# Cross-attention and feed-forward in one kernel: a new order of the work inside a slot, with keys made three units ahead

## The chip, the cores and the metric

The kernel runs on one core of one Trainium2 chip. The metric is the device time of one launch in microseconds (us). Inputs are laid out by the host (the context is handed over transposed); no arithmetic is done there.

## The reference

Four batches of 256 rows of 128 features attend to 512 context rows of 96 features with 16 heads of 64, and a feed-forward block follows. Everything is float32.

```python
h = layernorm(x)
q, k, v = h @ Wq, ctx @ Wk, ctx @ Wv                  # 16 heads of 64
attn = softmax(q @ k.T * 64 ** -0.5) @ v
x = x + attn @ Wo + bo
t = layernorm(x)                                       # the block's input
y = t + relu(t @ w1 + b1) @ w2 + b2                    # only expert 0 counts
out = x + layernorm(y) * gamma + beta
```

## The kernel before, in words

The work is cut into 32 units: unit u is batch u // 8 and pair of heads p = u % 8. Two heads of 64 fill 128 partitions. Five programs, one for each engine, are written out by hand and meet only at semaphores; each engine takes its own instructions in order, so a wait holds all that stands behind it.

A **slot** u is one turn of the loop over units. In it TensorE (PE) does, in this order: transposes of the first query tile of unit u's probabilities (L666, called T0 here), scores of unit u+1 (L654, S: twelve matmuls of 64 rows and 512 columns, run in pairs), transposes of the second query tile (T1), a piece of the values (VP: 128 context rows by 512 columns, kept for a later unit), the keys of unit u+2 (PK, into the bank ptr_hi), the product of unit u-1's probabilities with the values (PV, L679, into pv_bank), and the queries of unit u+2 (PQ, into proj_bank). VP, PK and PQ are three matmuls each (L615 to L617), since numbers are split into a high and a low half so that the fast fp32r format can be used. Some slots also do work of the batch before (fb) in pv_bank behind PV: the output projection at p = 1 and 2 (L685, one query tile in each, eight matmuls), the hidden layer at p = 4 and 5 (L700), the second layer at p = 6 (L708); the transposes of t stand in slot p = 4 in ptr_lo.

VectorE (DVE) takes in a slot: the copy of the upper transposes out of ptr_hi (L487), the negated row maxima of the four score tiles of unit u+1 (L478, one bank each), the reciprocals of the sums (L483), the low half of the keys (L459), attnT out of pv_bank (L493), and last the low half of the queries, q_lo (L468). ScalarE (ACT) takes the copy out of ptr_lo (L366), the four exponentials (L360), the high half of the keys (L352), values (L356) and of the queries, q_hi (L348), from which DVE makes q_lo. GpSimd (POOL) multiplies each probability tile by its reciprocal (L230, called norm here), and does the splits of the weights and of the context, and the layer norms' statistics.

There are eight PSUM banks: four for scores, ptr_lo and ptr_hi for the transposes, proj_bank, and pv_bank. The buffers in SBUF of q and k have two slots each, indexed by u % 2.

The lines of PE's loop that put the waits where they are:

```python
transpose_probs(u, 0)              # T0, behind lo_kept, hi_kept 2u and k_lo_made
scores(u + 1)                      # S waits q_lo_made and k_lo_made of unit u+1 inside
...
pe.wait_ge(q_lo_made, u + 2)       # proj_bank free for VP
```

## Time and profile before

| | |
|---|---|
| median of 3 runs | 293.56 us (291.53 to 293.64) |
| the profiled execution, own time | 291.48 us |
| its span in the trace | 289.7 us |
| PE matmul busy | 261.1 us (90%), 2472 instructions |
| DVE busy | 207.8 us (72%) |
| ACT busy | 183.5 us (63%) |
| POOL busy | 175.6 us (61%) |
| chain that ended last, by engine | PE 67%, ACT 14%, DVE 11%, POOL 4% |

Matmuls overlap in the array, so busy time of PE says how long it had something in flight, not that it ran at its peak. The chain that ended last is found by walking back from the last instruction to what released each one. Three quarters of it on PE and pieces of other engines in between means that PE sets the pace, with pauses in which it waits for a hand-over.

### The profile page before, as it was taken

The page shows a single profiled execution, that of the slowest core. Times are in us where ns is not written, and L with a number is a line of the kernel's source. Part 1 is how long each engine was busy: PE and PEld are TensorE (multiplying, and loading weights), DVE is VectorE, ACT ScalarE, POOL GpSimd, SP SyncE. Part 2 cuts the span into 40 slices and gives each one's busy share as a digit, 9 for nine tenths or more (in the row PEclk, how much of TensorE's full clock was granted, in tenths as well). Part 3 has the DMA queues.
Part 4 walks back from the last instruction along what each step waited for, and adds up shares of the span by engine and source line. Part 5 has one row for each costly group of instructions (what it writes and reads, how often), then busy time and mean ns, then how long its engine had stood idle before and what let it go on. Part 6 is the DMA issues. An engine that isn't in the chain of part 4 may idle for free.

```text
span 289.7 us, 6401 instructions
## 1 busy us (share of the span) xinstructions
PE 261.1 (90%) x2472; PEld 184.3 (64%) x2472; DVE 207.8 (72%) x501; ACT 183.5 (63%) x447; POOL 175.6 (61%) x209
## 2 busy tenths in 40 slices
PE   0876989999999997999999998999999999889984
PEld 0655656666666775666766775666766776566763
DVE  2667687887777668777777668777777668777434
ACT  3476666777777556687477567677477567677221
POOL 2469698885555457544595566545495655654742
PEclk9997799999999999999999999999999999999998
DMA  6920000000000000000000000000000000000000
GB/s 188 280 76 2 2 0 2 2 1 2 0 2 0 2 3 1 0 2 2 0 20 0 2 2 1 2 1 2 0 2 18 2 3 1 0 2 3 0 20 18
DMA packets 5582, 4.87 MB, mean 17 GB/s; under 512 B 496, under 2 KB 4592, under 8 KB 5552
## 3 DMA queue, kind: packets, MB, share of 16 engines
q1 hardware_dynamic: 5440, 4.26, 5.5%
q8 instruction: 20, 0.33, 0.5%
q10 hardware_dynamic: 112, 0.20, 0.3%
q14 instruction: 10, 0.08, 0.1%
HBM read 3.93 MB, written 0.52 MB: 15 GB/s over the span
## 4 chain that ended last, share of the span: by engine, by line
PE 67%; ACT 14%; DVE 11%; POOL 4%; DMA 2%; issue 1%; POOLq 0%; DVEq 0%
PE score_bank L654 15%; PE pv_bank L679 11%; ACT probs L360 7%; PE ptr_lo L666 7%; PE proj_bank L615 6%; PE ptr_hi L615 4%; PE pv_bank L685 4%; PE proj_bank L616 3%; PE proj_bank L617 3%; ACT values L356 3%; ACT k_hi L352 3%; DVE negmax L478 3%; PE ptr_hi L617 2%; PE ptr_hi L616 2%; PE pv_bank L700 2%; DVE q_lo L468 2%
## 5 line engine op out<-in xcount | busy, mean ns | idle before, releaser
L230 POOL TENSOR_TENSOR probs<-probs,rden 128x512 f32<-128x512 f32 x128 | 130.4, 1041 | 83.2 <-DVE rden L483 83.2
L360 ACT ACTIVATE probs<-score_bank,negmax 128x512 f32<-128x512 f32 x128 | 87.7, 692 | 37.3 <-DVE negmax L478 36.9
L478 DVE TENSOR_REDUCE negmax<-score_bank 128x1 f32<-128x512 f32 x128 | 84.1, 678 | 7.3 <-PE score_bank L654 7.1
L366 ACT ACTIVATE probsT<-ptr_lo 128x512 f32<-128x512 f32 x63 | 37.4, 593 | 37.6 <-PE ptr_lo L666 37.6
L679 PE MATMUL pv_bank<-probsT,values 128*64 128x256 f32 x496 | 60.4, 385 | 0.0
L487 DVE COPY probsT<-ptr_hi 128x512 f32<-128x512 f32 x63 | 43.1, 683 | 8.5 <-PE ptr_hi L666 8.5
L666 PEld LDWEIGHTS ptr_lo<-ident,probs 64*128 64x128 f32 x504 | 38.8, 141 | 15.6 <-issue 6.1
L679 PEld LDWEIGHTS pv_bank<-probsT,values 128*64 128x64 f32 x496 | 32.9, 136 | 23.6 <-issue 10.0
L666 PE MATMUL ptr_lo<-ident,probs 64*128 64x64 f32 x504 | 43.7, 228 | 4.2 <-ACT values L356 2.1
L666 PE MATMUL ptr_hi<-ident,probs 64*128 64x64 f32 x504 | 43.9, 228 | 0.0
L666 PEld LDWEIGHTS ptr_hi<-ident,probs 64*128 64x128 f32 x504 | 38.7, 141 | 0.4
L483 DVE RECIPROCAL rden<-den 128x1 f32<-128x1 f32 x128 | 20.5, 161 | 24.1 <-ACT probs L360 16.9
L654 PE MATMUL score_bank<-k_hi,q_hi 64*128 64x512 f32 x128 | 28.9, 446 | 8.2 <-DVE q_lo L468 8.2
L360 ACT ACTIVATION_READ_ACCUMULATOR probs<-score_bank,negmax 128x1 f32 x128 | 26.7, 208 | 0.0
L654 PE MATMUL score_bank<-k_hi,q_lo 64*128 64x512 f32 x128 | 25.9, 399 | 0.0
L654 PE MATMUL score_bank<-k_lo,q_hi 64*128 64x512 f32 x128 | 25.8, 397 | 0.0
L459 DVE TENSOR_TENSOR k_lo<-ptr_hi,k_hi 128x512 fp32r<-128x512 f32 x30 | 20.8, 692 | 5.4 <-ACT k_hi L352 3.4
L352 ACT ACTIVATE k_hi<-ptr_hi 128x512 fp32r<-128x512 f32 x30 | 18.0, 599 | 10.0 <-PE ptr_hi L617 10.0
L654 PEld LDWEIGHTS score_bank<-k_hi,q_hi 64*128 64x128 f32 x128 | 12.5, 190 | 11.6 <-DVE q_lo L468 10.2
L203 POOL TENSOR_TENSOR ve<-mv,eps 128x1 f32<-128x1 f32 (+2 forms) x15 | 3.3, 218 | 24.8 <-DVE mv L445 20.0
L356 ACT ACTIVATE values<-proj_bank 128x512 f32<-128x512 f32 x29 | 17.2, 593 | 0.1
L468 DVE SCALAR_TENSOR_TENSOR q_lo<-proj_bank,q_hi 128x256 fp32r<-128x256 f32 x30 | 12.6, 421 | 5.7 <-ACT q_hi L348 5.7
(173 smaller groups left out, 385.5 us busy)
## 6 DMA issues: line engine op xcount, KB each, us to landing
ctx_sb<-in_ctxT SPq DMA_DIRECT2D x1, 576.0 KB, 8.2
wq_sb<-in_Wq SPq DMA_DIRECT2D x2, 256.0 KB, 6.3
wo_sb<-in_Wo SPq DMA_DIRECT2D x1, 512.0 KB, 8.5
w_sb<-in_w SPq DMA_DIRECT2D x2, 256.0 KB, 7.7
wk_sb<-in_Wk SPq DMA_DIRECT2D x2, 192.0 KB, 5.9
wv_sb<-in_Wv SPq DMA_DIRECT2D x2, 192.0 KB, 5.4
x_sb<-in_x SPq DMA_DIRECT2D x1, 384.0 KB, 6.6
out<-out_sb SPq DMA_DIRECT2D x3, 128.0 KB, 1.8
```

The source lines that it names most:

```text
L230: nc.gpsimd.tensor_tensor(probs[:, u % 2, i, :], probs[:, u % 2, i, :], rden[:, u % 2, i:i + 1].to_broadcast([P, NK]), ALU.mult).then_inc( ...
L352: nc.scalar.activation(k_hi[:, u % 2, :], src[:, :], ACT.Copy).then_inc(k_hi_made, 1)
L356: nc.scalar.activation(values[:, kt, cols(half, HALF)], src[:, :], ACT.Copy).then_inc(v_kept, 1)
L360: nc.scalar.activation(probs[:, u % 2, i, :], score_bank[i][:, :], ACT.Exp, bias=negmax[:, u % 2, i:i + 1], accum_out=den[:, u % 2, i:i + ...
L366: nc.scalar.activation(probsT[:, u % 2, :, :, cols(2 * qt, DH)], src[:, :].rearrange("k (h t q) -> k h t q", h=2, t=KT), ACT.Copy).then_in ...
L459: nc.vector.tensor_tensor(lo, full, hi.bitcast(F32), ALU.subtract).then_inc(s_made, 1)
L478: nc.vector.tensor_reduce(negmax[:, u % 2, i:i + 1], score_bank[i][:, :], AX_X, ALU.max, negate=True).then_inc(maxed, 1)
L487: nc.vector.tensor_copy(probsT[:, u % 2, :, :, cols(2 * qt + 1, DH)], src[:, :].rearrange("k (h t q) -> k h t q", h=2, t=KT)).then_inc(hi_ ...
L615: nc.tensor.matmul(dst, w_hi, m_hi, start=True, stop=False)
L654: ins = nc.tensor.matmul(score_bank[2 * qt + h][:, :], qq[r, s, q], kk[r, s, :], start=(term == 0), stop=(term == 2))
L666: ins = nc.tensor.transpose(dst[:, cols(h * KT + kt, DH)], probs[r, u % 2, 2 * qt + h, cols(kt, P)], ident[r, r])
L679: ins = nc.tensor.matmul(pv_bank[cols(h, DH), 0:NQ], values[:, kt, c:c + DH], probsT[:, u % 2, h, kt, :], start=(kt == 0), stop=(kt == KT ...
```

## The change

All banks but the scores' get new owners, and the slot a new order.

- PE: T0, S, T1, then PV of unit u-1 at once; then the batch before's work, now in ptr_hi; PQ of unit u+2 in ptr_lo; PK of unit u+3 (was u+2) in proj_bank; VP last, in pv_bank. The waits for q_lo_made (q_lo of unit u+1) and for the batch before's work stand in front of T0. The transposes of t move from slot p = 4 to p = 3 (TT_SLOT).
- k_hi and k_lo get three slots instead of two; PK(2) is made ahead of the loop.
- ACT: the attnT copy moves here from DVE, between the second and third exponential; values come first in the slot after; k_hi stands behind the first copy; the batch before's copies and q_hi stand behind the third exponential and the fourth comes last.
- DVE: no attnT; k_lo stands between the first two reciprocals; the layer norm of t (norm2) right behind the second copy at p = 3; the residual, the y rows and the first layer norm's statistics (stats1, now in slots 1 and 2) behind the fourth maximum and ahead of the last two reciprocals.
- POOL: the same operations; the split of Wq's upper half moves from inside slot 0 to the top of slot 1, that of the context from slots 1, 3, 4 to 2, 6, 10, the first layer norm of the other rows (other_rows) from slot 2 to 3, x_and_bias from 5 to 7. Their transposes (XT_SLOTS) from slots 3, 4 to 4, 5.
- The pieces of the values are made in slots 0 to 27, which were 1 to 28.
- At the start DVE fills a tile with ones, and PE multiplies it four times (float32, 128 x 512) into a score bank before the first real matmul.

```diff
-        k_hi, k_lo = sb("k_hi", [P, 2, NK], F32R), sb("k_lo", [P, 2, NK], F32R)
+        k_hi, k_lo = sb("k_hi", [P, 3, NK], F32R), sb("k_lo", [P, 3, NK], F32R)
...
+            pe.wait_ge(ones_made, 1)
+            for _ in range(4):
+                nc.tensor.matmul(score_bank[3][:, :], ones[:, 0:P], ones[:, :], start=True, stop=True)
...
                 if u == 0:
                     pe.wait_ge(v_kept, 3)
                 else:
-                    pe.wait_ge(lo_kept, 2 * u)
+
+                    pe.wait_ge(q_lo_made, min(u + 2, UNITS))
+
                     pe.wait_ge(hi_kept, 2 * u)
...
                 transpose_probs(u, 0)
                 scores(u + 1)
                 pe.wait_ge(lo_kept, 2 * u + 1)
                 pe.wait_ge(hi_kept, 2 * u + 1)
                 transpose_probs(u, 1)
...
+                if u > 0:
+
+                    pe.wait_ge(attn_kept, u - 1)
+                    pe.wait_ge(v_kept, pieces_before(u))
+                    times_values(u - 1)
+                pe.wait_ge(hi_kept, 2 * u + 2)
+                if u in XT_SLOTS:
+                    transpose_x(XT_SLOTS[u])
+                if fb >= 0 and p in OUT_SLOTS:
+                    pe.wait_ge(ld_wo, 16)
+                    out_project(fb, p - OUT_SLOTS[0], ptr_hi, range(PAIRS))
+                if fb >= 0 and p == TT_SLOT:
+                    transpose_t(fb, ptr_hi)
...
+                    project_q(u + 2, ptr_lo)
+                if u + 3 < UNITS:
+
+                    pe.wait_ge(k_lo_made, u + 3)
...
+                    project_k(u + 3)
...
+                    value_piece(vb, half, kt, pv_bank)
```

On PE, a slot in the middle with an output projection. Before, from the end of T1 on:

```order
L615 MATMUL proj_bank<-wv_hi,ctx_hi 128x512 [waits q_lo_made]
L616 MATMUL proj_bank<-wv_lo,ctx_hi 128x512
L617 MATMUL proj_bank<-wv_hi,ctx_lo 128x512
L615 MATMUL ptr_hi<-ctx_hi,wk_hi 128x512 [waits hi_kept]
L616 MATMUL ptr_hi<-ctx_lo,wk_hi 128x512
L617 MATMUL ptr_hi<-ctx_hi,wk_lo 128x512
L679 MATMUL pv_bank<-probsT,values 64x256 [waits v_kept,hi_kept,lo_kept]
L679 MATMUL pv_bank<-probsT,values 64x256 x7
L615 MATMUL proj_bank<-xnT_hi,wq_hi 128x256 [waits v_kept]
L616 MATMUL proj_bank<-xnT_lo,wq_hi 128x256
L617 MATMUL proj_bank<-xnT_hi,wq_lo 128x256
L685 MATMUL pv_bank<-wo_sb,attnT 128x128 [waits ld_wo,attn_kept]
```

The same place in the changed program, up to the first row of the next slot's T0:

```order
L694 MATMUL ptr_hi<-wo_sb,attnT 128x128 [waits ld_wo,hi_kept]
L694 MATMUL ptr_hi<-wo_sb,attnT 128x128 x7
L624 MATMUL ptr_lo<-xnT_hi,wq_hi 128x256 [waits lo_kept]
L625 MATMUL ptr_lo<-xnT_lo,wq_hi 128x256
L626 MATMUL ptr_lo<-xnT_hi,wq_lo 128x256
L624 MATMUL proj_bank<-ctx_hi,wk_hi 128x512 [waits k_lo_made]
L625 MATMUL proj_bank<-ctx_lo,wk_hi 128x512
L626 MATMUL proj_bank<-ctx_hi,wk_lo 128x512
L624 MATMUL pv_bank<-wv_hi,ctx_hi 128x512 [waits attn_kept]
L625 MATMUL pv_bank<-wv_lo,ctx_hi 128x512
L626 MATMUL pv_bank<-wv_hi,ctx_lo 128x512
L675 MATMUL ptr_lo<-ident,probs 128x64 [waits x2_made,normed,hi_kept,q_lo_made]
```

PQ no longer ends the slot: PK and VP now stand between it and the wait for q_lo. And that wait stands ahead of T0, where it stood between T0 and S.

On DVE, a plain slot (no work of another batch). Before:

```order
L487 COPY probsT<-ptr_hi 128x8x64
L483 RECIPROCAL rden<-den 128x1
L478 TENSOR_REDUCE negmax<-score_bank 128x1
L483 RECIPROCAL rden<-den 128x1
L478 TENSOR_REDUCE negmax<-score_bank 128x1
L459 TENSOR_TENSOR k_lo<-ptr_hi,k_hi 128x512
L483 RECIPROCAL rden<-den 128x1
L493 COPY attnT<-pv_bank 128x256
L483 RECIPROCAL rden<-den 128x1
L468 SCALAR_TENSOR_TENSOR q_lo<-proj_bank,q_hi 128x256
```

The same place now:

```order
L502 COPY probsT<-ptr_hi 128x8x64
L498 RECIPROCAL rden<-den 128x1
L474 TENSOR_TENSOR k_lo<-proj_bank,k_hi 128x512
L498 RECIPROCAL rden<-den 128x1
L493 TENSOR_REDUCE negmax<-score_bank 128x1 x2
L498 RECIPROCAL rden<-den 128x1
L483 SCALAR_TENSOR_TENSOR q_lo<-ptr_lo,q_hi 128x256
L498 RECIPROCAL rden<-den 128x1
```

k_lo moved ahead of the third and fourth maximum, q_lo ahead of the last reciprocal, and attnT is gone. On ACT, at the same place, now:

```order
L357 ACTIVATE k_hi<-proj_bank 128x512
L365 ACTIVATE probs,den<-score_bank,negmax 128x512
L371 ACTIVATE probsT<-ptr_lo 128x8x64
L365 ACTIVATE probs,den<-score_bank,negmax 128x512
L377 ACTIVATE attnT<-pv_bank 128x256
L365 ACTIVATE probs,den<-score_bank,negmax 128x512
```

attnT now stands in front of the third exponential; before, ACT had k_hi and the values in that place.

## Rows read from the trace of the kernel before

**Rows 1.** Timeline, plain slot 7: start us, us, engine, line, operation, idle before.

```profile
74.36 0.50 PE L654 MATMUL score_bank<-k_hi,q_hi 64*128 64x512 f32 x2 [0.24 <-DVE q_lo L468]
75.36 1.29 DVE L478 TENSOR_REDUCE negmax<-score_bank 128x1 f32<-128x512 f32 x2 [0.45 <-PE score_bank L654]
...
76.08 0.69 ACT L360 ACTIVATE probs<-score_bank,negmax 128x512 f32<-128x512 f32 x1 [1.34 <-DVE negmax L478]
...
76.44 0.50 PE L615 MATMUL proj_bank<-wv_hi,ctx_hi 96*128 96x512 f32 x1
...
77.25 0.67 DVE L478 TENSOR_REDUCE negmax<-score_bank 128x1 f32<-128x512 f32 x1
...
78.21 1.95 PE L679 MATMUL pv_bank<-probsT,values 128*64 128x256 f32 x16
...
80.09 0.39 PE L615 MATMUL proj_bank<-xnT_hi,wq_hi 128*128 128x256 f32 x1
...
80.21 0.42 DVE L493 COPY attnT<-pv_bank 128x256 f32<-128x256 f32 x1
...
80.75 0.38 ACT L348 ACTIVATE q_hi<-proj_bank 128x256 fp32r<-128x256 f32 x1
...
81.16 0.43 DVE L468 SCALAR_TENSOR_TENSOR q_lo<-proj_bank,q_hi 128x256 fp32r<-128x256 f32 x1 [0.22 <-ACT q_hi L348]
...
81.64 0.51 PE L654 MATMUL score_bank<-k_hi,q_hi 64*128 64x512 f32 x2 [0.24 <-DVE q_lo L468]
```

**Rows 2.** Windows of slots 10 to 13: length, busy by engine, granted clock.

```profile
97.26:106.07 8.81, 8.81 (x86) 6.50 (x85) 6.38 (x16) 5.34 (x13) 4.83 (x6) 1.00 0.01 2
106.07:112.91 6.84, 6.84 (x70) 4.65 (x70) 5.78 (x14) 4.90 (x12) 3.13 (x5) 1.00 0.01 2
112.91:122.71 9.80, 8.34 (x76) 5.67 (x75) 7.72 (x17) 6.00 (x16) 6.76 (x10) 1.00 0.00 0
122.71:130.60 7.89, 7.89 (x75) 5.33 (x74) 5.82 (x13) 6.07 (x15) 4.12 (x5) 1.00 0.01 2
```

**Rows 3.** Windows by stage: slot 0, slot 1, slots 2-7, 8-15, 24-29.

```profile
19.43:25.51 6.08, 4.04 (x50) 3.24 (x51) 4.91 (x10) 4.11 (x10) 6.00 (x7) 0.99 0.00 0
25.51:35.54 10.03, 9.44 (x70) 6.84 (x70) 6.39 (x19) 5.65 (x15) 7.69 (x9) 0.67 0.01 3
35.54:80.69 45.15, 43.13 (x422) 28.87 (x422) 36.19 (x86) 33.04 (x81) 34.77 (x34) 1.00 0.01 1
80.69:146.79 66.10, 63.95 (x611) 44.55 (x610) 49.82 (x117) 44.42 (x110) 37.47 (x44) 1.00 0.01 1
...
212.96:262.87 49.91, 47.15 (x454) 33.00 (x453) 37.66 (x88) 32.95 (x82) 30.97 (x37) 1.00 0.02 4
```

**Rows 4.** Timeline, DVE's layer norm of t, in slot 11 and in the tail.

```profile
113.08 1.61 DVE L455 TENSOR_SCALAR t_sb<-x,mv,rs 128x128 f32<-128x128 f32 x2
...
279.37 0.35 DVE L455 TENSOR_SCALAR t_sb<-x,mv,rs 128x128 f32<-128x128 f32 x1 [0.94 <-POOL rs L205]
```

**Rows 5.** Timeline, start: first matmul, then queries of unit 0 on PE and ACT.

```profile
7.58 0.76 PE L615 MATMUL proj_bank<-ctx_hi,wk_hi 96*128 96x512 f32 x1 [7.58 <-DVE wk_lo L459]
...
10.83 0.50 PE L615 MATMUL ptr_hi<-xnT_hi,wq_hi 128*128 128x256 f32 x1
...
11.79 0.38 ACT L348 ACTIVATE q_hi<-ptr_hi 128x256 fp32r<-128x256 f32 x1 [1.13 <-PE ptr_hi L617]
```

**Rows 6.** Timeline, POOL: other_rows begins, and the norms behind it.

```profile
37.20 0.21 POOL L203 TENSOR_TENSOR ve<-mv,eps 128x6 f32<-128x6 f32 x1
...
41.86 4.04 POOL L230 TENSOR_TENSOR probs<-probs,rden 128x512 f32<-128x512 f32 x4
```

**Rows 7.** Timeline, slot 30 and the tail: scores of unit 31, y, last output projection.

```profile
263.39 0.47 PE L654 MATMUL score_bank<-k_hi,q_hi 64*128 64x512 f32 x2
...
270.48 0.42 DVE L512 TENSOR_TENSOR y_sb<-proj_bank,tb 128x256 f32<-128x256 f32 x1 [1.66 <-PE proj_bank L708]
...
273.32 1.83 PE L685 MATMUL score_bank<-wo_sb,attnT 128*128 128x128 f32 x14
```

More of the change, by code:

```diff
@@ L76, in xattn_ffn_kernel @@
         ident = sb("ident", [P, P])
+        ones = sb("ones", [P, 512])
         xn = sb("xn", [P, NT, D])
@@ L367, in keep_transposed, with keep_attn @@
                                      src[:, :].rearrange("k (h t q) -> k h t q", h=2, t=KT), ACT.Copy).then_inc(lo_kept, 1)
+            def keep_attn(u):
+                b, p = divmod(u, PAIRS)
+                act.wait_ge(pv_done, u + 1)
+                nc.scalar.activation(attnT[:, b % 2, p, :], pv_bank[:, 0:NQ], ACT.Copy).then_inc(attn_kept, 1)
             def keep_tT(fb):
                 act.wait_ge(tT_done, fb + 1)
-                nc.scalar.activation(tT[:, :], ptr_lo[:, 0:NQ], ACT.Copy).then_inc(tT_kept, 1)
+                nc.scalar.activation(tT[:, :], ptr_hi[:, 0:NQ], ACT.Copy).then_inc(tT_kept, 1)
             def keep_hidden(fb, k):
@@ L402, in _ @@
                 more = u + 1 < UNITS
-                if u - 1 in XT_SLOTS:
-                    keep_xT_hi(XT_SLOTS[u - 1])
+                if u > 0 and has_piece(u - 1):
+                    _, half, kt = piece_of(u - 1)
+                    keep_values(pieces_before(u - 1), half, kt)
+                if not more:
+                    keep_attn(u - 1)
                 keep_transposed(u, 0)
-                if fb >= 0 and p - 1 in HID_SLOTS:
-                    keep_hidden(fb, p - 1 - HID_SLOTS[0])
+                if 0 < u and u + 2 < UNITS:
+                    keep_k_hi(u + 2)
                 if more:
@@ L470, in keep_q_lo, with keep_k_lo @@
                                                op1=ALU.subtract).then_inc(q_lo_made, 1)
-            def keep_k_lo(u, src=ptr_hi):
+            def keep_k_lo(u, src=proj_bank):
                 dve.wait_ge(k_hi_made, u + 1)
-                low_half(k_lo[:, u % 2, :], src[:, :], k_hi[:, u % 2, :], k_lo_made)
+                low_half(k_lo[:, u % 3, :], src[:, :], k_hi[:, u % 3, :], k_lo_made)
             def row_max(u, i):
@@ L516, in finish_y @@
                     stats(st3, mv3, y_sb, t, ln3_stats, ln3_aggr, fb * TT + t)
+            nc.vector.memset(ones[:, :], 1.0).then_inc(ones_made, 1)
             dve.wait_ge(ld_x0, 16)
@@ L546, in _ @@
                 more = u + 1 < UNITS
-                if fb >= 0 and p - 1 in OUT_SLOTS:
-                    residual(fb, p - 1 - OUT_SLOTS[0], pv_bank)
-                if u - 1 in XT_SLOTS:
-                    keep_xT_lo(XT_SLOTS[u - 1])
-                if fb >= 0 and p == Y_SLOT + 1:
-                    finish_y(fb)
-                if not more:
-                    keep_attn(u - 1)
                 keep_transposed(u, 0)
@@ L729, in _ @@
             value_piece(0, 0, 3, pv_bank)
+            pe.wait_ge(v_kept, 1)
+            project_k(2)
             for u in range(UNITS - 1):
@@ new lines, in _ @@
+                if u in XT_SLOTS:
+                    transpose_x(XT_SLOTS[u])
+                if fb >= 0 and p in OUT_SLOTS:
+                    pe.wait_ge(ld_wo, 16)
+                    out_project(fb, p - OUT_SLOTS[0], ptr_hi, range(PAIRS))
+                if fb >= 0 and p == TT_SLOT:
+                    transpose_t(fb, ptr_hi)
+                if fb >= 0 and p in HID_SLOTS:
+                    hidden(fb, p - HID_SLOTS[0])
+                if fb >= 0 and p == Y_SLOT:
+                    second_layer(fb, y_bank(fb))
```

188 lines of the change are left out of this document (83 added, 105 removed).

## The prediction

> **What bounds the kernel now.** I read the windows by slot first. A plain slot in which nobody waits lasts 6.84 us, and PE is busy for all of it [rows 2]. So 6.84 us is PE's own work for T0, S, T1, VP, PK, PV and PQ. The output projection adds 8.81 - 6.84 = 1.97 us, the hidden layer 7.89 - 6.84 = 1.05 us [rows 2]. The second layer has as many matmuls of the same form as the output projection, so I take 1.97 us for it too, and 0.3 us for the transposes of t, which have a quarter of its matmuls or less. Eight slots of PE work then make 8 x 6.84 + 3 x 1.97 + 2 x 1.05 + 0.3 = 63.0 us. Slots 8 to 15 last 66.10 us [rows 3], so about 3.1 us are pauses; slots 16 to 23 repeat them.
>
> Then the timeline of a plain slot, for where the pause comes from. From one S to the next it lasts 81.64 - 74.36 = 7.28 us, 0.44 us above 6.84 [rows 1]. PE starts PQ at 80.09, ACT takes q_hi at 80.75, DVE q_lo at 81.16, and S starts at 81.64, held for q_lo [rows 1]: PQ is the last work of the slot, and only T0 covers 1.55 us of hand-overs. In slot 12, which lasts 9.80 us where 6.84 + 1.05 + 0.3 = 8.2 are work, q_lo stands behind DVE's layer norm of t, two operations of 1.61 us together [rows 2, 4]. The rest lies in the early slots: slot 1 lasts 10.03 us at a granted clock of 0.67, that is partly at 1.2 GHz instead of 2.4, after a slot 0 in which PE was busy 4.04 of 6.08 us [rows 3].
>
> **The change, part by part.** All times below count from the start of S in a slot (74.36 is zero).
>
> *Plain slot, q_lo.* The question is whether T0 of the next slot, which now waits for q_lo, comes later than PE's own work allows. DVE's first maximum starts at 1.00, ACT's exponential 0.72 behind it [rows 1]. The third maximum started at 2.89; now k_lo, of the same size as a maximum (0.67), stands ahead, and a reciprocal (I take 0.1): 3.66, so the third exponential could start at 4.38 [rows 1]. But attnT comes first on ACT. PV now starts where VP did, at 76.44 - 74.36 = 2.08; attnT could start 80.21 - 78.21 = 2.00 behind, at 4.08, and takes 0.38 there, as q_hi does for the same size: third exponential at 4.46 [rows 1]. It takes 0.69, so q_hi starts at 5.15. PQ is not the late one: it starts at 2.08 + (80.09 - 78.21) = 3.96, and its result is there 0.66 later [rows 1]. q_lo starts 0.41 behind q_hi, 5.56, and PE may go on 0.48 behind that, 6.04 [rows 1]. T0 lasts 263.39 - 262.87 = 0.52 (slot 29's window ends where slot 30's T0 begins [rows 3, 7]), so S could come at 6.56. PE's work asks for 6.84. So plain slots become 6.84 us, with 0.28 us of cover; without that cover each 0.1 us on the path of attnT, third exponential, q_hi and q_lo costs 0.1 us a slot, about 11 plain slots long. PK and VP, 0.9 us each, are the cover. Their own waits are early: k_lo is done at about 3.6 and PK starts at 3.96 + 0.6; attnT is done at 4.46, VP starts at about 5.4.
>
> *Slots with an output projection or the second layer* were without pause at 8.81 and stay: there T0 has 1.97 us more cover.
>
> *Layer norm of t (p = 3).* It goes from before q_lo to ahead of the first reciprocal, so it delays the third maximum. Its price: from 2 x 0.35 = 0.7 us as in the tail to 1.61 us as in slot 11 [rows 4]. In slot 11 POOL was multiplying at the same time; in the new place POOL waits for the reciprocal behind it, as in the tail, so I take 0.7. By the 1.61 us row the slot would last 8.4 us, and the whole 2.7 us more. The third exponential then starts at 3.66 + 0.7 + 0.72 = 5.08, the copy of t's transposes (0.38) behind it, q_hi at 6.15, q_lo at 6.56, T0 at 7.04, S at 7.56, where PE's work asks for 7.14. The slot becomes 7.5 us. The Trainium skill names a cause for such a difference (GPSIMD Engine Reference, section Specifications: GpSimd shares its SBUF interfaces with VectorE, and they contend where VectorE runs in a two-port mode); the two rows agree. By that rule, too, the two last 0.7 us where POOL stands still.
>
> *Hidden slots (p = 4, 5).* ACT's two hidden copies (about 0.8 us, estimated as two of q_hi's) delay q_hi to 5.95, so S could come at 7.4; PE asks for 7.89. They stay at 7.9. In slots 28 and 29 there is no VP any more, so PE asks for less than 7.4, and they last 7.4.
>
> Eight slots now: 2 x 6.84 + 2 x 8.81 + 7.5 + 2 x 7.9 + 8.8 = 63.4 us, with 0.15 for POOL's extra rows at p = 7: 63.55. **Slots 8 to 15: -2.5 us** against 66.10 [rows 3], **16 to 23: -2.5 us** as well. Slots 24 to 29: 6.84 + 2 x 8.81 + 7.5 + 2 x 7.4 = 46.8 against 49.91 [rows 3]: **-3.1 us**.
>
> *Slots 0 to 7* last 6.08 + 10.03 + 45.15 = 61.26 us [rows 3]. Now eight times 6.84 = 54.7, plus 0.3 in slot 0 (q_lo is on the path there), plus about 1.1 for the two groups of transposes of x and their copies. And a stall: other_rows holds POOL for 41.86 - 37.20 = 4.66 us [rows 6], and stands ahead of the first norm of slot 3. The fourth reciprocal ends the slot before, and by POOL's two norms of 1.0 us each [rows 6] the norms of that slot end about 1.2 us after S, so the first two end at 1.2 + 4.7 + 2.1 = 8.0, where T0 wants them at 6.3: near 2.0 us with the hand-overs. Sum 58.1, 3.2 less. From this I take back the lower clock. A mean of 0.67 over 10.03 us is 6.6 us at 1.2 GHz, by which PE loses 3.3 us at the most; the other bound is 0, where others are waited for in any case. I take 2.1, since S opens the slot's chain and PE was busy 9.44 of 10.03 us. And I let it fall again: by the same steps PE pauses 1.2 us in slot 0 for the copies of T1, which PQ waits for, and 0.9 us for q_lo, together as long as the 6.08 - 4.04 = 2.04 us of before [rows 3]. **-1.1 us**.
>
> *Start.* The four matmuls of ones: at full clock four of 256 columns take 1.05 us [rows 2], so four of 512 at 1.2 GHz take 4.2 us by estimate. The memset of the ones runs while DVE waits for its first load, so they start near 1.6 us and end near 6, ahead of the first real one at 7.58 [rows 5]. Bounds are 2.1 us (full clock), and twice the estimate, by which the start would come about 2.4 us late. If they lift the clock, PQ's result comes 0.66 behind its start instead of 11.79 - 10.83 = 0.96 [rows 1, 5], and the transposes of x about as much sooner: **-0.6 us**. Without a lift 0.
>
> *Tail.* In slot 30 PE waited for attnT ahead of the second layer; that goes, and y is ready sooner. But DVE now takes y and its statistics ahead of the last two reciprocals. The second layer starts at 3.96, its result is there about 2.1 later (1.97 and a hand-over), and y with its four statistics takes about 1.4 by estimate (0.42 for the first [rows 7], 0.25 each for the others): the third reciprocal at 7.5, two norms to 9.8, T1 of unit 31, and the output projection at 10.4. It stood at 273.32 - 263.39 = 9.93 [rows 7]. **+0.5 us**.
>
> **Sum:** -0.6 - 1.1 - 2.5 - 2.5 - 3.1 + 0.5 = -9.3 us on the profiled execution's 291.48: 282.2 us. That execution is 2.1 us below the median shown (293.56), so a median of the changed kernel may lie up to 2 us above the sum; the range takes this in.
>
> **The rivals.**
>
> *The clock does not fall in slot 1.* For it: PK(2) now fills 0.9 us of PE's pause ahead of slot 0, and the ones come first. Against it: the pauses inside slot 0 remain. The time would be 282.2 - 2.1 = 280.1 us. The Trainium skill (TensorE: Matmul & The Clock Gate, section Why this matters for your kernels) advises against pauses between bursts of matmuls and for warming up first, which speaks for this rival as far as the pauses here have shrunk; slot 1 of before shows the fall itself [rows 3].
>
> *The path to q_lo outlasts the slot.* The 0.28 us of cover is thin. If each hand-over to and from ACT takes 0.1 to 0.15 us more (attnT, exponential, q_hi, q_lo: about 0.6 us in all) a plain slot lasts 7.15, the ones at p = 3, 28 and 29 grow by 0.6: 11 x 0.3 + 5 x 0.6 = 6.3 us less gain at the most, and 286 to 288 us. That durations come from records speaks against it.
>
> *No change to speak of.* DVE and ACT are less busy than PE, but the same work in a new order may show the same pauses at another wait, such as the one for lo_kept ahead of PQ. The gain would be under 1%: 289 to 294 us.
>
> *Slower.* q_lo now heads the whole slot: where it is late T0 is late too, which before went ahead of the wait. If the path to it takes 1.2 us more than worked out (k_lo held by a late k_hi on ACT, so that maxima 3 and 4 come late on DVE), every slot but those with the long PE work would last 7.8 us, some 20 of them at +0.9: 282 + 18 = 300 us. It decides from 0.8 us more, with S at 7.4. The trace shows k_hi's source now a whole slot early, so it is unlikely.
>
> **How the numbers follow.** Forecast 282.2 us, 0.45; no fall of the clock, 0.28; longer q path, 0.14; no change, 0.08; slower, 0.05. The range from 278.5 to 287.5 holds the first two with their bounds (1.6 below 280.1, 3.3 - 2.1 of clock and the 2 us of the median above), and most of the third. What a measurement here can tell from no change is about 1%. Faster by over 1% are the first three, 0.87; same 0.08; slower 0.05.
>
> **What would show it.** Plain slots of 6.84 us without a wait ahead of T0 in the timeline; p = 3 at 7.5 us with t_sb at 0.35 us each; T0 of slot 4 held by POOL; a granted clock below 1 in slot 1; matmuls of ones ending before 7.6 us; the last output projection 10.4 us behind S. If T0 waits for q_lo in plain slots, the second rival holds.

## The result, and the profile after

| | before | after |
|---|---|---|
| median | 293.6 us (4 runs, 291.53 to 294.07) | 269.91 us (4 runs, 268.24 to 270.85) |
| profiled execution, own time | 291.48 us | 268.24 us |
| its span | 289.7 us | 266.5 us |

The ratio is 0.921, with a 95% interval of 0.915 to 0.926: the changed kernel is faster. Between the two profiled executions the gain is 23.2 us, where 9.3 were forecast (282.2 us). The time lies below the range (278.5 to 287.5).

The page of the changed kernel: busy time of each engine.

```profile
PE 244.2 (92%) x2480; PEld 181.9 (68%) x2480; DVE 191.8 (72%) x471; ACT 194.3 (73%) x478; POOL 175.7 (66%) x209
```

PE's busy time fell from 261.1 to 244.2 us although it has 8 instructions more (the ones). The work was said to be the same in a new order; 17 us of "busy" went all the same. Some 3 of them are the clock of slot 1, where PE was busy for 9.44 us [rows 3] and now for 6.46. The rest is the first sign that busy time held something besides work.

The windows by stage answer to [rows 3]: slot 0, slot 1, slots 2 to 7, 8 to 15, 16 to 23, 24 to 29, and slot 30 with the tail. Columns: stretch and length, busy time (instructions) of PE, its weight loads, DVE, ACT, POOL, granted clock, share of the DMA engines, GB/s.

```profile
18.32:25.00 6.68, 4.68 (x53) 3.72 (x54) 5.09 (x11) 4.51 (x12) 6.18 (x7) 1.00 0.00 0
25.00:31.76 6.76, 6.46 (x69) 4.66 (x69) 5.98 (x19) 5.85 (x17) 5.70 (x7) 1.00 0.02 5
31.76:74.46 42.70, 39.35 (x422) 28.61 (x422) 33.45 (x80) 34.21 (x86) 34.88 (x34) 1.00 0.00 1
74.46:134.04 59.58, 58.77 (x611) 44.38 (x611) 45.37 (x109) 47.46 (x119) 38.83 (x46) 1.00 0.01 2
134.04:194.07 60.03, 58.95 (x611) 44.34 (x612) 45.35 (x109) 47.50 (x119) 39.26 (x47) 1.00 0.01 4
194.07:239.15 45.08, 42.19 (x448) 31.62 (x449) 33.68 (x80) 35.53 (x90) 30.43 (x36) 1.00 0.02 5
239.15:266.50 27.35, 20.36 (x222) 16.80 (x222) 12.97 (x40) 8.47 (x24) 13.28 (x23) 1.00 0.04 11
```

Against the same stages of before (slots 16 to 23 lasted 66.17 us there, slot 30 with the tail 26.83 us):

| stage | forecast | measured | missed by |
|---|---|---|---|
| start, to T0 of slot 0 | -0.6 | -1.1 | 0.5 |
| slots 0 to 7 | -1.1 | -5.1 | 4.0 |
| slots 8 to 15 | -2.5 | -6.5 | 4.0 |
| slots 16 to 23 | -2.5 | -6.1 | 3.6 |
| slots 24 to 29 | -3.1 | -4.8 | 1.7 |
| slot 30 and tail | +0.5 | +0.5 | 0 |

The miss is spread over all stages with whole slots, so it is something that each slot has. The windows of single slots answer to [rows 2]: plain slot 7, then slot 10 (output projection), 11 (p = 3), 12 (hidden layer).

```profile
67.92:74.46 6.54, 6.46 (x71) 4.67 (x71) 5.37 (x12) 5.63 (x16) 6.38 (x6) 1.00 0.00 1
89.18:97.35 8.17, 8.17 (x86) 6.44 (x85) 5.91 (x15) 5.84 (x14) 6.59 (x9) 1.00 0.01 3
97.35:104.47 7.12, 6.64 (x73) 4.84 (x73) 5.62 (x13) 5.86 (x15) 4.99 (x7) 1.00 0.00 1
104.47:111.78 7.31, 7.31 (x73) 5.41 (x73) 5.36 (x12) 6.39 (x18) 6.05 (x9) 1.00 0.01 2
```

Slot 10 has the 86 matmuls it had, was busy for its whole length before, and still lost 8.81 - 8.17 = 0.64 us. So 8.81 was not PE's own work, though no idle time shows in the window. The rows of its second half say where the time went. Before, PE and then, of another view, its weight loads (start, duration, [idle before <- releaser]):

```profile
100.41 0.40 PE L617 MATMUL proj_bank<-wv_hi,ctx_lo 96*128 96x512 f32 x1
100.72 0.50 PE L615 MATMUL ptr_hi<-ctx_hi,wk_hi 96*128 96x512 f32 x1
101.06 0.40 PE L616 MATMUL ptr_hi<-ctx_lo,wk_hi 96*128 96x512 f32 x1
...
103.50 0.38 PE L615 MATMUL proj_bank<-xnT_hi,wq_hi 128*128 128x256 f32 x1
...
104.09 2.05 PE L685 MATMUL pv_bank<-wo_sb,attnT 128*128 128x128 f32 x16
```

```profile
100.72 0.19 PEld L615 LDWEIGHTS ptr_hi<-ctx_hi,wk_hi 96*128 96x128 f32 x1 [0.36 <-DVE probsT L487]
...
104.09 1.86 PEld L685 LDWEIGHTS pv_bank<-wo_sb,attnT 128*128 128x128 f32 x16 [0.18 <-DVE attnT L493]
```

And the changed kernel's slot 10, PE:

```profile
93.64 2.05 PE L694 MATMUL ptr_hi<-wo_sb,attnT 128*128 128x128 f32 x16
95.44 0.36 PE L624 MATMUL ptr_lo<-xnT_hi,wq_hi 128*128 128x256 f32 x1
...
95.88 0.40 PE L624 MATMUL proj_bank<-ctx_hi,wk_hi 96*128 96x512 f32 x1
96.12 0.40 PE L625 MATMUL proj_bank<-ctx_lo,wk_hi 96*128 96x512 f32 x1
```

Read the distances from start to start, not the durations. A matmul of 512 columns in a run that nothing disturbs starts 0.24 us behind the one before (95.88, 96.12). Before, the first matmul of PK stood 0.31 us behind VP's last and the next 0.34 us behind it. From PQ's first to the output projection were 104.09 - 103.50 = 0.59 us, and now from PQ's first to PK 0.44. The output projection lasted 1.98 us (to 106.07), and now 95.44 - 93.64 = 1.80. A matmul's end is modelled, so "busy" can cover a short pause between matmuls. Two kinds of places have such pauses: those where the weights of the next matmul are held by a semaphore (the 0.36 us for probsT, the 0.18 us for attnT), and those where the tiling of the array changes: the operand form in the rows is 64\*128 for T0, S, T1, 128\*64 for PV and 128 columns wide on full rows (96\*128, 128\*128) for all else.

In those forms the order of before is T1, VP and PK, PV, PQ, T0: four changes a slot. Now it is T1, PV, PQ and PK and VP, T0: three.

### The profile page after: what moved, and what is told of

Same layout as the page of the kernel before. It is cut to its first block and busy times, and to the rows that moved or that the text cites. A ratio compares the mean times of both kernels' runs of the same rounds, so it can differ in the third digit from the quotient of the medians.

```text
span 266.5 us, 6430 instructions
## 1 busy us (share of the span) xinstructions
PE 244.2 (92%) x2480; PEld 181.9 (68%) x2480; DVE 191.8 (72%) x471; ACT 194.3 (73%) x478; POOL 175.7 (66%) x209
## 5 line engine op out<-in xcount | busy, mean ns | idle before, releaser
L493 DVE TENSOR_REDUCE negmax<-score_bank 128x1 f32<-128x512 f32 x128 | 81.9, 682 | 1.2 <-PE score_bank L663 0.5
L675 PEld LDWEIGHTS ptr_hi<-ident,probs 64*128 64x128 f32 x504 | 37.8, 138 | 0.2
L663 PE MATMUL score_bank<-k_hi,q_hi 64*128 64x512 f32 x128 | 28.0, 433 | 0.6 <-DVE q_lo L483 0.6
L365 ACT ACTIVATION_READ_ACCUMULATOR probs<-score_bank,negmax 128x1 f32 x128 | 25.8, 202 | 0.0
L377 ACT ACTIVATE attnT<-pv_bank 128x256 f32<-128x256 f32 x31 | 11.9, 385 | 15.0 <-PE pv_bank L688 15.0
L474 DVE TENSOR_TENSOR k_lo<-proj_bank,k_hi 128x512 fp32r<-128x512 f32 x31 | 20.9, 674 | 0.9 <-ACT k_hi L357 0.8
L361 ACT ACTIVATE values<-pv_bank 128x512 f32<-128x512 f32 x29 | 17.6, 606 | 2.6 <-PE pv_bank L626 2.6
L357 ACT ACTIVATE k_hi<-proj_bank 128x512 fp32r<-128x512 f32 x31 | 18.4, 594 | 0.0
L353 ACT ACTIVATE q_hi<-ptr_lo 128x256 fp32r<-128x256 f32 x30 | 11.4, 381 | 9.1 <-PE ptr_lo L626 9.1
L483 DVE SCALAR_TENSOR_TENSOR q_lo<-ptr_lo,q_hi 128x256 fp32r<-128x256 f32 x30 | 12.5, 417 | 7.4 <-ACT q_hi L353 6.4
```

The source lines that it names most:

```text
L357: nc.scalar.activation(k_hi[:, u % 3, :], src[:, :], ACT.Copy).then_inc(k_hi_made, 1)
L361: nc.scalar.activation(values[:, kt, cols(half, HALF)], src[:, :], ACT.Copy).then_inc(v_kept, 1)
L365: nc.scalar.activation(probs[:, u % 2, i, :], score_bank[i][:, :], ACT.Exp, bias=negmax[:, u % 2, i:i + 1], accum_out=den[:, u % 2, i:i + ...
L474: nc.vector.tensor_tensor(lo, full, hi.bitcast(F32), ALU.subtract).then_inc(s_made, 1)
L493: nc.vector.tensor_reduce(negmax[:, u % 2, i:i + 1], score_bank[i][:, :], AX_X, ALU.max, negate=True).then_inc(maxed, 1)
L663: ins = nc.tensor.matmul(score_bank[2 * qt + h][:, :], qq[r, s, q], kk[r, s3, :], start=(term == 0), stop=(term == 2))
```

## The experiments

Two theories stood against each other: **the changes of tiling** cost the time (one less in each slot), or **the waits in line** do (PK for the copy out of ptr_hi, the other batch's work for attnT), behind which weights are not loaded ahead. A third, that the order of DVE and ACT alone made it, could reach PE in slot 10 only through such waits, and so falls under the second. The experiments below weigh them in slot 10, since PE is busy there for the whole slot and the path to q_lo has more time there than in a plain slot.

The kernels of the next four parts ran once each, so that their whole times carry no interval. What is compared is slot 10. In each of their traces, and in the changed kernel's, the six slots with an output projection (9, 10, 17, 18, 25, 26) agree within 0.04 us.

### Small matmuls between PK and VP: the price of a change

Five small float32 matmuls go into a part of pv_bank that VP overwrites; nothing is left out. The control has all five at full width ("fffff", as in the diff), the next has the middle one as a pair of 64-column tiles ("ffcff", two changes of tiling more), the last has three such pairs ("cfcfc", six more).

```diff
+            def extra(pattern):
+                for kind in pattern:
+                    if kind == "f":
+                        nc.tensor.matmul(pv_bank[:, 0:DH], ones[:, 0:P], ones[:, 0:DH], start=True, stop=True)
+                    else:
+                        for h in range(2):
+                            nc.tensor.matmul(pv_bank[cols(h, DH), 0:DH], ones[:, 0:DH], ones[:, 0:DH],
+                                             start=True, stop=True)
...
                         pe.wait_ge(attn_kept, u)
+                        extra("fffff")
```

> The changed kernel with five small matmuls of the full array (128 rows, 128 columns of weights, 64 columns moved, float32) put between PK and VP in slots 1 to 27, written to a bank that VP overwrites. Control for the two that follow: it adds instructions but no change of the array's tiling. Both theories expect the same: each small matmul about 0.05 to 0.1 us, so 0.3 to 0.5 us a slot, 8 to 13 us in all where PE sets the pace: a profiled run of 276 to 281 us.

> The same, but the third of the five is a pair of 64-column tiles, as in the product with the values: one trip from the full array to column tiles and back, two changes of tiling. Theory A (a change of tiling costs PE about 0.2 us each, and the new order has one fewer in a slot): 0.3 to 0.5 us a slot more than the control, 8 to 13 us in all. Theory B (changes of tiling are free; what fell away are waits that kept weights from being loaded ahead): within 1 us of the control.

> The same with the first, third and fifth as such pairs: three trips to column tiles and back between PK and VP. Theory A: three times the difference of the one-trip kernel to the control, 0.9 to 1.5 us a slot, 25 to 40 us in all. Theory B: within 2 us of the control.

Measured 291.02, 296.76 and 309.17 us. Windows of slot 10, first the control:

```profile
95.45:104.76 9.31, 9.31 (x98) 7.58 (x97) 5.91 (x15) 5.84 (x14) 6.64 (x9) 1.00 0.01 2
```

With one pair:

```profile
97.31:106.80 9.49, 9.49 (x100) 7.62 (x99) 5.91 (x15) 5.84 (x14) 6.65 (x9) 1.00 0.01 3
```

With three pairs:

```profile
102.70:112.62 9.92, 9.92 (x103) 7.55 (x102) 5.91 (x15) 5.84 (x14) 6.55 (x10) 1.00 0.01 3
```

The control cost more than estimated: 9.31 - 8.17 = 1.14 us for five matmuls, 0.23 each. That doesn't touch the comparison. One trip to 64-column tiles and back adds 0.18 us, three add 0.61: 0.20 a trip, 0.10 for each change, where 0.3 to 0.5 a trip were expected. The whole says the same: three trips cost 18.2 us, of which 2.1 lie ahead of slot 1, where no extra matmul stands (T0 of slot 0 came 0.93 us later, and slot 0 lasted 1.17 us longer at a granted clock of 0.78); the other 16.1 over 27 slots are 0.20 each. So changing the tiling costs something that a steady row of the same matmuls does not have. The Trainium skill (TensorEngine Tiling (Array Packing), section Key Properties) has this rule, which the prediction did not weigh: changing the tiling mode drains the engine. These runs agree with it, and price it for 64-column matmuls at 0.10 us a change.

### The same with longer matmuls

0.10 us a change seemed too little for what was to be explained. The question was whether a change costs more behind longer matmuls. Here three extra matmuls have 256 columns; the control is all full (as in the diff), the other has its middle one as a pair of tiles ("fcf").

```diff
-                        extra("fffff")
+                        extra("fff")
```

> The changed kernel with three matmuls of the full array that move 256 columns (float32) between PK and VP in slots 1 to 27: control for the next one. About 0.35 us a slot where PE sets the pace: slots 9 and 10 from 8.17 to 8.5 to 9.1 us.

> The same with the second of the three as a pair of 64-column tiles that move 256 columns: one trip to column tiles, two changes of tiling. With 64 columns one trip cost 0.18 to 0.20 us more than its control. Theory F (behind longer matmuls a change waits for more to finish, as the 0.24 us suggest by which slots 9 and 10 of the changed kernel are shorter than with four changes a slot): 0.3 to 0.5 us more than the control in slots 9 and 10. Rival (a change costs the same behind any matmul): 0.2 us more.

Measured 295.65 and 306.18 us. Slot 10 of the control:

```profile
96.98:106.45 9.47, 9.47 (x94) 7.59 (x93) 5.91 (x15) 5.84 (x14) 6.62 (x9) 1.00 0.01 3
```

With the pair:

```profile
101.12:110.96 9.84, 9.84 (x95) 7.33 (x95) 5.91 (x15) 5.83 (x14) 6.57 (x10) 1.00 0.01 3
```

A trip costs 0.37 us, 0.18 a change, nearly twice the price of the 64-column one. The runs show the two prices and not their cause. The pair is one matmul more than the one that it replaces, but that is little of the 0.37: PV is four such pairs and takes 1.88 us, 0.47 a pair with a change of tiling included, and a full matmul of the control takes (9.47 - 8.17) / 3 = 0.43.

### One more trip without one more instruction

PV is cut in two and PQ (queries in the diff) stands between its halves: the same instructions, two changes of tiling more.

```diff
-                    times_values(u - 1)
+                    times_values(u - 1, (0, 1) if u + 2 < UNITS else (0, 1, 2, 3))
...
+                if 0 < u < UNITS - 2 and u + 2 != PAIRS:
+                    queries()
+                if 0 < u < UNITS - 2:
+                    times_values(u - 1, (2, 3))
```

> The changed kernel with the product with the values cut in two halves and the three matmuls of the queries put between the halves (slots 1 to 29 but slot 6): no instruction is added, but one trip from column tiles to the full array and back. attnT comes 0.45 us later. Theory A: slots with an output projection, where the queries' path has time to spare, grow from 8.17 us to 8.5 to 8.7 us; plain slots grow by 0.3 to 0.5 us through the later attnT in any case. Theory B: the slots with an output projection stay at 8.17 us within 0.05.

Measured 281.5 us. Slot 10:

```profile
92.47:101.05 8.58, 8.58 (x86) 6.43 (x85) 5.82 (x16) 5.61 (x14) 6.58 (x9) 1.00 0.01 3
```

It is 8.58 - 8.17 = 0.41 us longer. PE's row holds the same 86 matmuls and is still "busy" for all of it. Two waits have to be looked at before the 0.41 is put down to two changes. PQ now stands nearer behind T1, whose copy out of ptr_lo it needs:

```profile
95.06 1.08 PE L688 MATMUL pv_bank<-probsT,values 128*64 128x256 f32 x8
96.07 0.39 PE L624 MATMUL ptr_lo<-xnT_hi,wq_hi 128*128 128x256 f32 x1
...
96.62 1.08 PE L688 MATMUL pv_bank<-probsT,values 128*64 128x256 f32 x8
```

The copy ended at 95.97, and the first half of PV took 96.07 - 95.06 = 1.01 us; the second, behind which nothing is waited for, took 1.02 (the output projection starts at 97.64): that wait costs nothing to speak of. The other does: q_lo ended at 100.99, and the next T0 came 0.37 us behind VP's last matmul, where the changed kernel has 0.32. Without those 0.05 us the two changes cost 0.36, 0.18 each: with the kernel's own matmuls a change costs what the 256-column test says.

### Before, with PV between VP and PK

This takes the waits in line out of the kernel before and leaves its four changes of tiling: when PE comes to PK the copy out of ptr_hi is long done, when it comes to the output projection attnT is. DVE's k_lo stands behind the fourth reciprocal (in the diff) and ACT's k_hi just ahead of q_hi, to fit.

```diff
                     value_piece(vb, half, kt)
+                if u > 0:
...
+                    times_values(u - 1)
                 if u + 2 < UNITS:
...
                     project_k(u + 2, ptr_hi)
...
-                if u > 0:
...
-                    times_values(u - 1)
...
                 if more:
                     row_rden(u + 1, 3)
+                if u + 2 < UNITS:
+                    keep_k_lo(u + 2)
```

> The kernel before with the product with the values (PV) moved from behind PK to between VP and PK; k_hi and k_lo move behind the fourth exponential and the fourth reciprocal, since their source comes 1.9 us later. The number of changes of tiling in a slot stays four. PK no longer comes before the copy of T1's upper half out of its bank is done. Theory A1 (a part of what the new order won is this in-line wait, 0.1 us, and the weights that could not be loaded ahead because of it, 0.1 us): slots 9 and 10, where the queries' path has time to spare, 8.81 to 8.6 us. Rival (all of it came from changes of tiling): they stay at 8.81 us. Plain slots are expected to grow in both, to 7.8 to 8.5 us, since q_hi now waits for k_hi, so the whole is slower than before: 292 to 305 us.

Measured 296.59 us, against 294.31 for the median of the kernel before in the same series: the plain slots grew to 7.95 us, since the keys' low half (k_lo) now comes late and T0, which stands behind it, waits for it. The slot with the output projection, where this is hidden, answers the question:

```profile
102.22:110.62 8.40, 8.40 (x86) 6.58 (x85) 6.29 (x16) 5.23 (x13) 4.83 (x6) 1.00 0.00 0
```

Its PE rows, from PK on:

```profile
107.57 0.50 PE L615 MATMUL ptr_hi<-ctx_hi,wk_hi 96*128 96x512 f32 x1
...
108.39 0.28 PE L615 MATMUL proj_bank<-xnT_hi,wq_hi 128*128 128x256 f32 x1
...
108.74 1.95 PE L685 MATMUL pv_bank<-wo_sb,attnT 128*128 128x128 f32 x16
```

PK and PQ together went from 0.90 + 0.59 to 0.82 + 0.35 us, the output projection from 1.98 to 1.88. **8.81 became 8.40, where 8.6 was expected: the two waits in line cost 0.41 us of the 0.64. The other 0.23 us, from 8.40 to the 8.17 of the changed kernel, go with the fourth change of tiling**, near the 0.18 that the cut PV showed. Both theories hold, each for its part. The 0.23 is a difference between two kernels that differ in more than the change of tiling, so it is less firmly shown than the 0.41.

One thing else changed with the tiling. T0, T1, PV and the output projection are float32, S, VP, PK and PQ fp32r, and the changed kernel has two stretches of float32 in slot 10 where the kernel before and this one have three. The 256-column control answers this rival: it puts one more stretch of float32 between PK and VP without a change of tiling, and its three matmuls cost 0.43 us each. The output projection's eight of 128 columns cost 8.17 - 6.39 = 1.78 us (6.39 is a plain slot of this order with PE busy throughout, shown below), 0.44 for 256 columns. Nothing is left for the change of format.

### The ones, taken away and put in alone

```diff
-            pe.wait_ge(ones_made, 1)
-            for _ in range(4):
-                nc.tensor.matmul(score_bank[3][:, :], ones[:, 0:P], ones[:, :], start=True, stop=True)
```

> The changed kernel without the four matmuls of ones at the start. Theory C (they bring PE to its full clock before its first real matmul; the start gained 1.1 us by them): slot 0 starts 0.9 to 1.2 us later, and the granted clock in slots 0 and 1 stays 1.00 because the pauses there are filled by PK(2) and the new order: about 1 us slower than the changed kernel. Rival D (the ones also keep the clock from falling in slot 1): the clock falls to 0.5 in slot 1 as it did before, 2 to 3 us slower.

The changed kernel without them: 271.65 us (4 runs, 269.69 to 272.2), ratio to before 0.922 (0.918 to 0.926). With them it was 0.921 (0.915 to 0.926), so the ratios do not tell the two apart, and what the ones do has to be read from the traces. First rows of PE in the changed kernel, with the ones:

```profile
1.45 5.15 PE L724 MATMUL score_bank<-ones 128*128 128x512 f32 x8 [1.45 <-DVE ones L528]
7.12 0.47 PE L624 MATMUL proj_bank<-ctx_hi,wk_hi 96*128 96x512 f32 x1 [0.51 <-DVE wk_lo L474]
7.42 0.40 PE L625 MATMUL proj_bank<-ctx_lo,wk_hi 96*128 96x512 f32 x1
```

And without them, where the same matmuls start 0.56 us apart instead of 0.30. That is the pace of the lower of the clock's two levels, 1.2 for 2.4 GHz, though the granted clock of this stretch reads 1.00 in the profile.

```profile
7.33 0.77 PE L624 MATMUL proj_bank<-ctx_hi,wk_hi 96*128 96x512 f32 x1 [7.33 <-DVE wk_lo L474]
7.89 0.63 PE L625 MATMUL proj_bank<-ctx_lo,wk_hi 96*128 96x512 f32 x1
```

T0 of slot 0 came at 19.99 us instead of 18.32, 1.7 us later where 0.9 to 1.2 were expected. Slot 0 was longer too, 7.55 for 6.68 us:

```profile
19.99:27.54 7.55, 4.84 (x54) 3.63 (x55) 5.25 (x12) 5.26 (x15) 6.23 (x7) 1.00 0.01 2
```

But the clock did not fall, not there and not in slot 1 (6.77 us at 1.00). So it isn't the ones that keep the clock up in slots 0 and 1 of the changed kernel, but something in the rest of the change. In slot 4 of this run the clock fell, behind a stop of PE for POOL:

```profile
49.61 0.24 PE L675 MATMUL ptr_lo<-ident,probs 64*128 64x64 f32 x1 [2.08 <-POOL probs L235]
```

```profile
49.61:58.43 8.82, 8.39 (x74) 6.61 (x75) 5.74 (x13) 5.85 (x15) 4.19 (x5) 0.81 0.01 2
```

Then the kernel before with the same ones, by the same lines as an addition:

> The kernel before with the memset and the four matmuls of ones alone. Theory C: about 1 us faster at the start, the clock still falls in slot 1; ratio to before 0.996. Rival D: slot 1 keeps its full clock and lasts about 8 us instead of 10: 3 us faster, ratio 0.99.

292.09 us (10 runs, 289.88 to 294.06), ratio 0.994 (0.990 to 0.998). T0 of slot 0 came at 18.52 instead of 19.43 [rows 3], but the clock was low again in slots 0 and 1:

```profile
18.52:25.88 7.36, 5.30 (x51) 4.47 (x51) 4.83 (x10) 4.20 (x10) 6.18 (x7) 0.80 0.00 0
25.88:35.24 9.36, 8.36 (x71) 5.89 (x71) 6.39 (x19) 5.65 (x15) 7.56 (x9) 0.82 0.01 4
```

So the ones bring the start forward and no more; they don't hold the clock through slots 0 and 1. Of the 0.91 us at T0 of slot 0, 0.30 are left at T0 of slot 2 (35.24 for 35.54).

### Three pauses that were left

Three waits of the changed kernel could be moved (scale_other_rows is the second half of other_rows; in slot 30 finish_y goes behind the last reciprocal): T0 of slot 4 stands 2.09 us behind POOL's other_rows, T1 of slots 16 and 24 waits 0.37 us for POOL's finish_rows, and in slot 30 the last reciprocals stand behind the rows of y.

```diff
+            def scale_other_rows():
...
+                if u == 4:
+                    scale_other_rows()
...
-                if fb >= 0 and p == 7:
-                    finish_rows(fb)
                 if u + 1 < UNITS:
                     norm(u + 1, 2)
                     norm(u + 1, 3)
                 if fb >= 0 and p == 7:
+                    finish_rows(fb)
                     store_rows(fb)
...
-                if fb >= 0 and p == Y_SLOT:
+                if fb >= 0 and p == Y_SLOT and u < UNITS - 2:
                     finish_y(fb)
...
+                if u == UNITS - 2:
+                    finish_y(fb)
```

> The changed kernel with three waits taken away that its trace shows: (a) in slot 30 the y rows go behind the last two reciprocals on DVE: T1 of unit 31 comes 1.7 us sooner, the tail 1.7 us shorter; (b) the last step of the other rows' layer norm (scale, 1.5 us on POOL) goes to the top of slot 4: slot 3 lasts 7.1 instead of 8.55 us; (c) the y rows' normalisation goes behind the fourth norm at p = 7: slots 16 and 24 last 6.55 instead of 7.00 us. If all three are on the path: 4 us less than the changed kernel, 264 to 266 us. If they only hand the time on to the next wait: within 1 us of it.

265.63 us (4 runs, 264.55 to 266.42), ratio 0.902 (0.899 to 0.906). The tail with slot 30 went from 27.35 to 25.85 us (1.7 less were expected), slots 16 and 24 from 7.00 to 6.74 (6.55 were expected). Slot 3, which ended with the 2.09 us and lasted 8.55 us:

```profile
38.89:45.79 6.90, 6.45 (x69) 4.69 (x70) 5.50 (x13) 5.76 (x15) 6.82 (x8) 1.00 0.00 0
```

### The path to q_lo

A plain slot of the changed kernel lasts 6.54 us, and T0 waits for q_lo in it, so something other than PE's work sets it. The timeline of slot 7 (S started at 68.44) answers to [rows 1]:

```profile
72.49 0.39 ACT L377 ACTIVATE attnT<-pv_bank 128x256 f32<-128x256 f32 x1 [0.42 <-PE pv_bank L688]
...
72.89 0.69 ACT L365 ACTIVATE probs<-score_bank,negmax 128x512 f32<-128x512 f32 x1
...
73.98 0.42 DVE L483 SCALAR_TENSOR_TENSOR q_lo<-ptr_lo,q_hi 128x256 fp32r<-128x256 f32 x1
...
74.97 0.48 PE L663 MATMUL score_bank<-k_hi,q_hi 64*128 64x512 f32 x2
```

First theory: the attnT copy on ACT holds the third exponential. The copy goes back to DVE, between the third and the fourth maximum, with the three moves above kept.

```diff
                     exp_tile(u + 1, 1)
-                    if u > 0:
-                        keep_attn(u - 1)
                     exp_tile(u + 1, 2)
...
                     row_max(u + 1, 2)
+                    if u > 0:
+                        keep_attn(u - 1)
                     row_max(u + 1, 3)
```

> The kernel better_abc with attnT copied by DVE between the third and the fourth maximum, instead of by ACT ahead of the third exponential. Theory E (in slots without other work the next slot is held by the path attnT, third exponential, q_hi, q_lo, and attnT holds the exponential for 0.15 to 0.2 us): plain slots 6.54 to about 6.4 us, slots at p = 3 from 7.11 to about 6.95, slots 28 and 29 from 7.30 to about 7.15; in all 2 us less than better_abc, 263 to 264 us. Rival (q_lo is held by its place behind the maxima on DVE, and attnT there makes it later): plain slots 6.6 us or more, the whole not faster than better_abc.

266.14 us (4 runs, 264.99 to 267.96), ratio 0.910 (0.902 to 0.917): no better, plain slots at 6.55 us, slots 1 and 2 at 7.09. In a plain slot whose S starts at 67.43:

```profile
71.10 0.16 DVE L500 RECIPROCAL rden<-den 128x1 f32<-128x1 f32 x1
71.18 0.67 DVE L495 TENSOR_REDUCE negmax<-score_bank 128x1 f32<-128x512 f32 x1
...
71.89 0.69 ACT L369 ACTIVATE probs<-score_bank,negmax 128x512 f32<-128x512 f32 x1 [0.82 <-DVE negmax L495]
```

The third exponential starts 4.46 us behind S, as with the copy on ACT (72.89 - 68.44 = 4.45). The theory fell: two things held it equally long, and taking one away shows nothing. The other is the second reciprocal, which waits for the second exponential, with the third maximum queued behind it. So both were moved:

```diff
-                    row_rden(u + 1, 1)
                     row_max(u + 1, 2)
+                    row_rden(u + 1, 1)
```

> The kernel better_attn_dve with the second reciprocal moved from ahead of the third maximum to behind it. In that kernel the second reciprocal waits for the end of the second exponential (it starts 3.7 us behind S), and so the third maximum and with it q_lo come no sooner than when attnT stood on ACT. Theory E2 (two paths of the same length hold the third exponential: attnT on ACT, and the second exponential by way of that reciprocal; only both together shorten the slot): plain slots 6.54 to 6.40 us, slots at p = 3 and slots 28 and 29 shorter by 0.1 to 0.2 us, in all 1.5 to 2.5 us less than better_attn_dve. Rival (PE's own work is 6.54 us in a plain slot and q_lo only arrives with it): plain slots stay at 6.54 us.

**262.99 us** (4 runs, 262.3 to 264.23), ratio 0.901 (0.895 to 0.907), against a median before of 291.61 in the same series. That is clearly below the changed kernel's 0.921 (0.915 to 0.926), but no different from the 0.902 of the three moves alone, whose series had a median before of 294.31. The traces do show a gain over these: the span is 260.5 us where it was 263.3, with 1.3 us of it in slots 0 to 7, 0.9 in slots 8 to 29, and 0.6 ahead of slot 0, where the edit moves nothing. A plain slot:

```profile
64.89:71.28 6.39, 6.39 (x70) 4.66 (x70) 5.50 (x13) 5.38 (x14) 6.36 (x6) 1.00 0.01 4
```

It lasts 6.39 us with PE busy throughout, so this is what PE's instructions take in the new order, its three changes of tiling included: 0.45 us less than the 6.84 of before [rows 2]. Slots 28 and 29 did not get shorter (7.30 us), and those at p = 3 by only 0.06 us (7.05); 0.1 to 0.2 were expected of both.

## Why the prediction was wrong, point by point

**The step that failed: "So 6.84 us is PE's own work for T0, S, T1, VP, PK, PV and PQ."** It was read from a window in which PE was busy for its whole length, and then carried into an order with other neighbours. The 6.84 us held the pauses at changes of tiling and at PK's wait. In the new order the same work takes 6.39 us. From it followed "Slots with an output projection or the second layer were without pause at 8.81 and stay": they went to 8.17 and 8.41 us (and the first of each pair, slot 9, had had a pause before: it lasted 9.26 us); and "They stay at 7.9" for the hidden slots: 7.31. In slots 8 to 15 that is 2 x 0.64 + 2 x 0.59 + 0.39 = 2.85 us, and 0.6 for the two plain slots. With 0.4 for p = 3, a term of its own (below), and the 0.15 for POOL's rows, which slot 15 did not show, it is the 4.0 us of the table. In slots 16 to 23 and 24 to 29 the same terms make 3.6 and 1.7 us, after 0.46 us that slots 16 and 24 lost to POOL's rows of the slot before. In slots 0 to 7 some 2 of the 4.0 us are this step's, the others the clock's.

**The term of the clock** was the other miss. I kept 2.1 us of loss for a fall in slot 1; the granted clock was 1.00 there, and the slot lasted 6.76 us. The rival at 0.28 had this right, worth 2.1 us. Of its two reasons the ones are not it, since the clock held without them; PK(2) ahead of slot 0 was not tested by itself. The pauses inside slot 0, by which I let it fall, did not decide: PE paused there for 2.00 us, as long as the 2.04 of before, and for 2.7 us in the kernel without ones, and the clock held in both. But the profiled execution was the fastest of the four, and its mean granted clock was 1.0; the others, with 0.985 to 0.994, took 1.6 to 2.6 us more. Where in those it was low no trace shows. With that a step of its own in the range, "a median of the changed kernel may lie up to 2 us above the sum", came true: 269.91 - 268.24 = 1.7 us.

**The path to q_lo was worked out right**, though not its part. I gave 6.56 us from S to S, with PE's work at 6.84 as the bound; it measured 74.97 - 68.44 = 6.53. By that text T0 would not wait for q_lo in plain slots. It does, ahead of slot 7:

```profile
67.92 0.14 PEld L675 LDWEIGHTS ptr_lo<-ident,probs 64*128 64x128 f32 x1 [0.50 <-DVE q_lo L483]
```

Of these 0.50 us some 0.35 stand at this place in slots that wait for nothing too (0.37 in the 64-column control); the other 0.15 are what the slot is longer than 6.39. By what the prediction named as its own test the second rival would hold, and yet it does not: the path did not grow, the work beside it shrank below it.

**p = 3** was given 7.5 us by the path and lasts 7.12. The layer norm of t took 0.30 us each where nothing of POOL's runs beside it, as the 0.35 of the tail said and the 1.61 of slot 11 [rows 4] did not. The sum also added whole durations, where DVE's next instruction starts before the last one's duration is over: from the layer norm to the third maximum (101.92) it took 1.24 us, where the sum had 0.7 + 0.67 + 0.1 = 1.47. The third exponential came 4.76 us behind S instead of 5.08.

```profile
100.68 0.60 DVE L470 TENSOR_SCALAR t_sb<-x,mv,rs 128x128 f32<-128x128 f32 x2
```

**The stop ahead of slot 4's T0** was to be near 2.0 us with the hand-overs, and is 2.09:

```profile
47.08 0.24 PE L675 MATMUL ptr_lo<-ident,probs 64*128 64x64 f32 x1 [2.09 <-POOL probs L235]
```

**The start** was given 0.6 us and brought 1.1, out of two terms that I had otherwise. The ones ended at 6.6 (forecast near 6; they took 5.15 us where 4.2 were estimated), and the clock was at its upper level from the first real matmul on. That was worth 19.99 - 18.32 = 1.7 us, since the keys' matmuls went at twice the rate too, and my term counted the queries and the transposes only. Against it, the new order without the ones comes to T0 at 19.99, 0.56 us later than the 19.43 of before [rows 3], where I had the new work ahead of the loop at nothing. The estimate for the ones was too small at its root: the 1.05 us of the hidden layer are two float32 matmuls of 256 columns, which show as four rows, and not four. By the 0.43 us of the 256-column control the four of 512 would take, by estimate, 3.5 us at the upper level and 7 at the lower; 5.15 lies between.

**The tail** was right in sign and size: +0.5 us. S of unit 31 at 239.67, the output projection at 250.09, 10.42 us behind, where I gave 10.4. This answers to [rows 7]:

```profile
239.67 0.47 PE L663 MATMUL score_bank<-k_hi,q_hi 64*128 64x512 f32 x2
...
250.09 1.83 PE L694 MATMUL score_bank<-wo_sb,attnT 128*128 128x128 f32 x14
```

Of the rivals, "no change" and "slower" had nothing for them. No rival said that PE's own row of instructions could shrink, and so the range ended at 278.5: its lower bound took PE's work as fixed.

## What to carry to other kernels

A stretch in which PE is busy throughout is not a stretch of work alone: look at the distances from start to start, compare them with the steady distance of the same form, and count what is over. Each change between 64-row, 64-column and full tiling has a price (0.10 to 0.18 us here where it was measured by itself), and so has each wait in line behind which weights are not loaded ahead; an order that groups work by tiling and puts each product well behind what it waits for shortens the row without taking out an instruction. Where two engines hold the same next step equally long, taking one away shows nothing: move both before the theory is dropped.
